# DLRM tower on one core: layer 1 by whole tiles, a last block in two pieces, and smaller edits to the copies

## The chip, the core and the metric

The kernel runs on one core of one Trainium2 chip. The metric is the device time of one execution in microseconds (us). TensorE (PE) does the matmuls and transposes, VectorE (DVE) and ScalarE (ACT) the elementwise work, GpSimd (POOL) here issues gathers, SyncE (SP) issues plain transfers. PSUM is the memory that PE writes its results to, SBUF the one it reads from.

## The reference

512 samples, each with 128 dense values and 26 table ids. All in fp32:

```python
e = jnp.stack([tbl_0[ids[:, 0]], ..., tbl_25[ids[:, 25]]], axis=1)      # 512 x 26 x 128
combined = jnp.concatenate([dense[:, None, :], e], axis=1)              # 512 x 27 x 128
interactions = jnp.einsum('bfd,bgd->bfg', combined, combined)
iu, ju = jnp.triu_indices(27, k=1)
z = jnp.concatenate([dense, interactions[:, iu, ju]], axis=1)           # 128 + 351
h = jnp.concatenate([z, dense], axis=1)                                 # 607
h = jnp.maximum(h @ W_top1 + b_top1, 0.0)                               # 512 wide
h = jnp.maximum(h @ W_top2 + b_top2, 0.0)                               # 256 wide
y = h @ W_top3                                                          # 1 wide
```

Eight tables have 1000 rows, the others 1250, 12500 or 125000.

## The kernel before, in words

The batch is worked in 16 units of 32 samples, 8 blocks of 64 and 4 tiles of 128. There is no loop on the device and no scheduler: each engine has one written stream, and semaphores tie the streams together.

**Gathers.** The 18 large tables are gathered by 72 indirect DMAs, issued one after another by POOL: four for each unit (`rows`, L218) and one for each block, with its last two tables (`rest_rows`, L221). In each block the rest comes last. They set when a unit's rows are there (`rows_in`, `rest_in`).

**One-hot stage.** The 8 small tables (`HOT`) are looked up by matmul. A table is padded to 1024 rows, 8 parts of 128. ACT copies it in the reduced format fp32r (`table_hi`, L259), DVE makes the remainder (`table_lo`, L356), and for each of the 64 parts an engine compares 512 ids with the part's row numbers: DVE in one instruction (L366, 48 parts), ACT in two (`distance` L245, then `one_hot` L250, 16 parts, the 4th and 8th of each table). PE multiplies each part twice, with hi (L488) and lo (L490). After a table ACT copies the PSUM bank to `whole_t` (L267). The first turns of gathered units stand between the tables (`TURN_EARLY`).

**A block.** PE turns each unit with four transposes (L416) into a bank of `turn_ps`, ACT copies it into its place in `features_t` (`place_unit`, L237), a ring of three blocks with 32 slots for each sample. The rest is turned at L423 and placed by DVE (`place_rest`, L350), and DVE also places the small tables' columns (`place_whole`, L342). Then `products` (L447) is one matmul of 28 columns for each of 64 samples, into one of two banks of `gram_ps`. Its wanted entries are copied into `pairs` in 16 copies, 4 by ACT (`pairs_of_act`, L292) and 12 by DVE (`pairs_of_dve`, L385); in the last block they are shared 8 and 8. A copy is of 27x128 or 27x96 elements. DVE then folds the two halves together (`fold`, L395).

**A tile.** When a tile's two blocks are folded, layer 1 is four parts of one dense matmul (`layer1_dense`, L453) and four matmuls over the pairs (`layer1_pairs`, L458; the matmul is fp32, which the profile counts as two, so a part is "x2" and "x8"). Two parts of tile t-1 follow the products of each block of tile t, one ahead of that block's turns and one behind. After the second block come ACT's relu (L301), layer 2 (L466), relu (L306), and after the next block's products layer 3 (L473), result (L310). PE does all of it in the order written, so what stands ahead on PE sets when a turn is made. `TURN_AFTER[n]` names the turns that follow the products of block n: a number is a unit, "r2" is the rest of block 2.

**The end.** After the last block PE finishes layer 1 and layer 2 of tile 2, then layer 1 of tile 3 over four different banks, its layer 2 part by part (L532) as ACT's relus come out, then layer 3 of tile 2 and of tile 3.

## Time and profile before

| | |
|---|---|
| time, median of 3 runs | 129.87 us (129.22 to 130.04) |
| profiled execution, its own time | 129.68 us |
| its span, first to last instruction | 127.9 us |
| mean granted TensorE clock | 0.947 of full |
| busy: PE / DVE / ACT / POOL | 91.5 / 77.2 / 70.7 / 78.2 us |
| POOL's gathers L218, L221 | 68.8 us in 64, 8.5 us in 8 |

The time is 1.8 us more than the span. POOL's busy time is that of its issuing of gathers. No engine is busy through the span, so the chain of waits, not a share, tells what sets the end. Of the clock, 1.0 is 2.4 GHz and 0.5 is 1.2 GHz.

### The profile page before, as it was taken

How to read it: one execution, taken by the hardware profiler on the slowest of the kernel's cores; microseconds unless marked ns; L12 is line 12 of the kernel's file. 1: busy time of each engine (PE TensorE's matmuls, PEld its weight loads, DVE VectorE, ACT ScalarE, POOL GpSimd, SP SyncE). 2: the span in 40 equal slices, each digit the busy share in tenths (PEclk: the TensorE clock that was granted, in tenths of full speed). 3: DMA queues.
4: the chain of work that ended last, by engine and by line, in shares of the span. 5: the costliest groups of instructions: out<-in, count | busy, mean ns of one | idle time of the engine just before them, and what ended most of it. 6: DMA issues, size and time to landing. Idle time of an engine off the chain costs nothing.

```text
span 127.9 us, 3489 instructions
## 1 busy us (share of the span) xinstructions
PE 91.5 (72%) x1468; PEld 75.9 (59%) x1468; DVE 77.2 (60%) x178; ACT 70.7 (55%) x131; POOL 78.2 (61%) x79
## 2 busy tenths in 40 slices
PE   0006899998988799764840898795685957295994
PEld 0003677785855687652740798775675837295991
DVE  0386965878785786199999409639496294180001
ACT  1236928999998997468431308346173362173332
POOL 2378888888888888777787777787878740000000
PEclk9999999999999999998599559999999999859999
DMA  4899997599102121122212122121212120000000
GB/s 93 254 348 415 412 386 219 144 413 380 46 27 64 33 54 41 46 67 50 58 46 56 46 62 62 46 66 42 60 47 62 46 62 8 0 0 5 0 0 0
DMA packets 6533, 13.64 MB, mean 107 GB/s; under 512 B 1907, under 2 KB 2934, under 8 KB 6390
## 3 DMA queue, kind: packets, MB, share of 16 engines
q1 hardware_dynamic: 3254, 7.91, 17.1%
q0 software_dynamic: 2304, 4.72, 13.6%
q10 hardware_dynamic: 960, 0.79, 2.2%
q8 instruction: 11, 0.18, 0.6%
q14 instruction: 4, 0.03, 0.1%
HBM read 13.42 MB, written 0.00 MB: 105 GB/s over the span
## 4 chain that ended last, share of the span: by engine, by line
POOL 59%; issue 19%; PE 13%; DMA 5%; ACT 1%; POOLq 1%; DVE 0%
POOL rows L218 53%; POOL rest_rows L221 6%; PE layer_ps L458 4%; DMA ids_sb<-in_ids 3%; DMA rest_rows<-in_gathered_tables,row_at 2%; PE layer_ps L466 2%; PE turn_ps L458 1%; PE layer_ps L453 1%; PE gram_ps L447 1%; POOLq L183 1%; ACT hidden_t L301 1%; PE rest_ps L458 1%; PE gram_ps L532 1%; PE layer_ps L532 1%; PE gram_ps L473 0%
## 5 line engine op out<-in xcount | busy, mean ns | idle before, releaser
L218 POOL DMA_INDIRECT rows<-in_gathered_tables,row_at x64 | 68.8, 1075 | 23.0 <-issue 19.2
L385 DVE COPY pairs<-gram_ps 27x128 f32<-27x128 f32 (+1 forms) x92 | 32.9, 358 | 20.4 <-PE gram_ps L447 19.2
L488 PE MATMUL gram_ps<-one_hot,table_hi 128*128 128x512 f32 x64 | 28.3, 442 | 13.8 <-DVE one_hot L366 11.3
L490 PE MATMUL gram_ps<-one_hot,table_lo 128*128 128x512 f32 x64 | 27.0, 421 | 0.0
L488 PEld LDWEIGHTS gram_ps<-one_hot,table_hi 128*128 128x128 f32 x64 | 13.1, 205 | 19.2 <-DVE table_lo L356 10.4
L237 ACT COPY features_t<-turn_ps 128x512 f32<-128x512 f32 x16 | 17.0, 1063 | 9.7 <-PE turn_ps L416 9.6
L366 DVE TENSOR_SCALAR one_hot<-hot_ids_sb,row_ids 128x512 fp32r<-128x512 int32 x48 | 20.7, 486 | 2.4 <-PE gram_ps L490 2.4
L292 ACT COPY pairs<-gram_ps 27x128 f32<-27x128 f32 (+1 forms) x36 | 12.5, 348 | 16.1 <-PE gram_ps L447 15.8
L447 PE MATMUL gram_ps<-features_t 128*27 128x28 f32 x1024 | 13.8, 203 | 5.7 <-issue 4.3
L447 PEld LDWEIGHTS gram_ps<-features_t 128*27 128x27 f32 x1024 | 12.0, 113 | 8.2 <-issue 7.7
L458 PE MATMUL layer_ps<-pairs,w_pairs_sb 128*128 128x128 f32 x104 | 15.9, 302 | 1.4 <-DVE pairs L395 1.4
L416 PE MATMUL turn_ps<-ident,rows 128*128 128x128 f32 x64 | 10.4, 287 | 8.2 <-DMA rows<-in_gathered_tables,row_at 7.0
L458 PEld LDWEIGHTS layer_ps<-pairs,w_pairs_sb 128*128 128x128 f32 x104 | 14.9, 220 | 1.7 <-DVE pairs L395 1.7
L490 PEld LDWEIGHTS gram_ps<-one_hot,table_lo 128*128 128x128 f32 x64 | 13.2, 206 | 2.4
L416 PEld LDWEIGHTS turn_ps<-ident,rows 128*128 128x128 f32 x64 | 7.7, 146 | 9.8 <-issue 6.1
L356 DVE TENSOR_TENSOR table_lo<-table_sb,table_hi 128x1024 fp32r<-128x1024 f32 (+1 forms) x9 | 9.9, 1107 | 5.1 <-ACT table_hi L259 5.0
L259 ACT ACTIVATE table_hi<-table_sb 128x1024 fp32r<-128x1024 f32 (+1 forms) x9 | 8.5, 958 | 5.8 <-DMA hot_ids_sb<-in_hot_ids 3.8
L245 ACT ACTIVATE distance<-hot_ids_sb,row_ids 128x512 f32<-128x512 int32 x16 | 11.4, 710 | 0.0
L250 ACT ACTIVATE one_hot<-distance 128x512 fp32r<-128x512 f32 x16 | 10.1, 632 | 1.7 <-PE gram_ps L490 0.4
L221 POOL DMA_INDIRECT rest_rows<-in_gathered_tables,row_at x8 | 8.5, 1067 | 2.4 <-issue 2.4
L466 PE MATMUL layer_ps<-hidden_t,w_sb 128*128 128x128 f32 x48 | 6.1, 281 | 3.9 <-ACT hidden_t L301 3.9
L466 PEld LDWEIGHTS layer_ps<-hidden_t,w_sb 128*128 128x128 f32 x48 | 5.6, 192 | 4.4 <-issue 3.0
(47 smaller groups left out, 66.0 us busy)
## 6 DMA issues: line engine op xcount, KB each, us to landing
table_sb<-in_hot_tables SPq DMA_DIRECT2D x7, 512.0 KB, 7.4
hot_ids_sb<-in_hot_ids SPq DMA_DIRECT2D x8, 256.0 KB, 7.0
rows<-in_gathered_tables,row_at POOLq DMA_INDIRECT x64, 2.8
w_pairs_sb<-in_w_pairs SPq DMA_DIRECT2D x1, 1024.0 KB, 7.7
table_sb<-in_hot_tables ACTq DMA_DIRECT2D x1, 512.0 KB, 3.7
w_dense_sb<-in_w_dense SPq DMA_DIRECT2D x1, 512.0 KB, 5.0
w_sb<-in_w SPq DMA_DIRECT2D x1, 512.0 KB, 8.5
dense_rows<-in_dense ACTq DMA_DIRECT2D x1, 256.0 KB, 6.8
```

The source lines that it names most:

```text
L218: pool.indirect_dma_start(rows[:, 2 * n + h, m, :], None, gathered_tables, bass.IndirectOffsetOnAxis(ap=row_at[:, n, at:at + 1], axis=0)). ...
L221: pool.indirect_dma_start(rest_rows[:, n, :], None, gathered_tables, bass.IndirectOffsetOnAxis(ap=row_at[:, n, GATHERS - 1:GATHERS], axis= ...
L237: act.copy(unit_columns(u), turn_ps[:, u % 2, :].rearrange("p (s b) -> p s b", b=UNIT)).then_inc(placed, 1)
L292: last = act.copy(*pair_block(n, j, k))
L366: nc.vector.tensor_scalar(one_hot[:, i % ring, :], hot_ids_sb[:, n, :], row_ids[:, c:c + 1], None, ALU.is_equal).then_inc(one_hot_dve, 1)
L385: last = nc.vector.tensor_copy(*pair_block(n, j, k))
L416: last = nc.tensor.transpose(turn_ps[:, u % 2, m * P:(m + 1) * P], rows[:, u, m, :], ident[:, :])
L447: last = nc.tensor.matmul(gram_ps[32 * j:32 * j + FEATURES, n % 2, q, 0:2 * COLUMNS], features_t[:, b, 0:FEATURES], features_t[:, b, 0:2 * ...
L458: last = nc.tensor.matmul(at[m], w_pairs_sb[:, i, m * P:(m + 1) * P], pairs[:, t % 2, 0, i, :], start=False, stop=(i == PAIR_PARTS - 1))
L466: last = nc.tensor.matmul(at[m], w2_sb[:, i, m * P:(m + 1) * P], hidden1_t[:, i, :], start=(i == 0), stop=(i == n1 - 1))
L488: nc.tensor.matmul(hot_bank(n), table_hi[:, n % 3, c * dim:(c + 1) * dim], one_hot[:, i % ring, :], start=(c == 0), stop=False)
L490: nc.tensor.matmul(hot_bank(n), table_lo[:, n % 3, c * dim:(c + 1) * dim], one_hot[:, i % ring, :], start=False, stop=(c == HOT_PARTS - 1) ...
```

## The change

- **Whole tiles.** Layer 1 of a tile, all four parts, stands on PE right behind the products and the first turns of the tile's own second block. So it waits there for both folds of that tile. Layer 2 and layer 3 follow the products of the next tile's first block. On ACT the four relus of layer 1 stand behind the second block's placing, and those of layer 2, with the result, behind the pair copies of the next block. Turns that stand behind layer 1 are listed in `TURN_LATER`.
- **Last block in two pieces** (`PIECES` has 9 entries): products, copies and fold of the last 64 samples are done for 32 and 32.
- **Place order.** The transposes of a unit write PSUM at a stride of 16 elements, so that ACT's placing reads 512 elements in a row and writes runs of 16.
- **Pair copies** are 8 by ACT and 8 by DVE in every block.
- **One-hot parts.** ACT makes one of eight (the sixth) and DVE seven. `table_lo` is made in two halves for every table, and PE waits for each half.
- **Gathers.** In each block the rest is gathered first, and its turn stands ahead of the units.
- **The end.** Layer 3 and the result of tile 2 no longer stand there.

PE around block 5, the second of tile 2. The names: `features_t` into `gram_ps` are the products, `rows` into `turn_ps` the turn of a unit, `rest_rows` that of a rest, `pairs` and `whole_t` are layer 1, `hidden_t` with `w_sb` is layer 2. Before, from the products of block 5 to the layer 3 of tile 1 behind those of block 6:

```order
L447 MATMUL gram_ps<-features_t 27x28 x64
L453 MATMUL layer_ps<-whole_t,w_dense_sum 128x128
L458 MATMUL layer_ps<-pairs,w_pairs_sb 128x128 x4
L416 MATMUL turn_ps<-ident,rows 128x128 x4
L423 MATMUL rest_ps<-ident,rest_rows 128x128
L453 MATMUL layer_ps<-whole_t,w_dense_sum 128x128
L458 MATMUL layer_ps<-pairs,w_pairs_sb 128x128 x4
L466 MATMUL layer_ps<-hidden_t,w_sb 128x128 x8
L447 MATMUL gram_ps<-features_t 27x28 x64
L473 MATMUL layer_ps<-hidden_t,columns_sb 1x128 x2
```

And after, the products of block 5 and what follows them up to the first part of layer 1:

```order
L469 MATMUL gram_ps<-features_t 27x28 x64
L443 MATMUL rest_ps<-ident,rest_rows 128x128
L436 MATMUL turn_ps<-ident,rows 128x4x32 x4
L475 MATMUL layer_ps<-whole_t,w_dense_sum 128x128
L480 MATMUL layer_ps<-pairs,w_pairs_sb 128x128 x4
```

The second and third part follow, and then, from the pairs of the fourth part on, with layer 2 and 3 of tile 2 at the end:

```order
L480 MATMUL layer_ps<-pairs,w_pairs_sb 128x128 x4
L436 MATMUL turn_ps<-ident,rows 128x4x32 x4
L469 MATMUL gram_ps<-features_t 27x28 x64
L488 MATMUL layer_ps<-hidden_t,w_sb 128x128 x8
L495 MATMUL layer_ps<-hidden_t,columns_sb 1x128 x2
```

Before, the layer 1 parts behind block 5 are the last two of tile 1; after, all four are of tile 2, and need block 5's own copies and fold. Layer 2 moved from ahead of block 6's products to behind them, and one tile on.

ACT, before, from the pair copies of block 5 to the placings after block 6:

```order
L292 COPY pairs<-gram_ps 27x8x16 x2
L292 COPY pairs<-gram_ps 27x2x3x16 x2
L237 COPY features_t<-turn_ps 128x16x32
L301 ACTIVATE hidden_t<-layer_ps,columns_sb 128x128 x4
L306 ACTIVATE hidden_t<-layer_ps,columns_sb 128x128 x2
L310 ACTIVATE y_row<-layer_ps 1x128
L292 COPY pairs<-gram_ps 27x8x16 x2
L292 COPY pairs<-gram_ps 27x2x3x16 x2
L237 COPY features_t<-turn_ps 128x16x32 x2
```

And after, from the placing of unit 12, behind the pair copies of block 5, to the result of tile 2:

```order
L250 COPY features_t<-turn_ps 128x32x16
L316 ACTIVATE hidden_t<-layer_ps,columns_sb 128x128 x4
L250 COPY features_t<-turn_ps 128x32x16
L307 COPY pairs<-gram_ps 27x8x16 x2
L307 COPY pairs<-gram_ps 27x2x3x16 x2
L307 COPY pairs<-gram_ps 27x8x16 x2
L307 COPY pairs<-gram_ps 27x2x3x16 x2
L321 ACTIVATE hidden_t<-layer_ps,columns_sb 128x128 x2
L325 ACTIVATE y_row<-layer_ps 1x128
```

The relus of layer 2 moved from behind those of layer 1 to behind the next copies, and the last placing of a tile (unit 13 here) now stands behind the relus of layer 1, which wait for layer 1 on PE.

The diff, cut to its core:

```diff
-TURN_EARLY = {1: (0,), 2: (1, "r0"), 3: (2,), 5: (3, "r1"), 6: (4,)}
-
-TURN_AFTER = {0: (5, "r2"), 1: (6, 7, "r3"), 2: (8, 9, "r4"), 3: (10,), 4: (11, "r5", 12), 5: (13, "r6"), 6: (14, 15, "r7"), 7: ()}
-LAYER1_AFTER = ((0, 1), (2, 3))
+TURN_EARLY = {1: ("r0", 0), 2: (1, "r1"), 3: (2,), 5: (3, "r2"), 6: (4,)}
+
+TURN_AFTER = {0: (5,), 1: ("r3", 6), 2: ("r4", 8), 3: (9,), 4: (11,), 5: ("r6", 12), 6: ("r7", 14), 7: (15,), 8: ()}
+TURN_LATER = {0: (), 1: (7,), 2: (), 3: ("r5", 10), 4: (), 5: (13,), 6: (), 7: (), 8: ()}
...
+    whole = [(n * BLOCK, BLOCK) for n in range(7)]
+    return whole + [(7 * BLOCK, UNIT), (7 * BLOCK + UNIT, UNIT)]
...
-    act_share = [i for i, (n, c) in enumerate(hot_list) if c % 4 == 3]
+    act_share = [i for i, (n, c) in enumerate(hot_list) if c == 5]
...
-            return slots[:, first_gathered:first_rest, at:at + UNIT]
+            return features_t[:, at:at + UNIT, first_gathered:first_rest]
+
+        def turned_unit(u):
+
+            return turn_ps[:, u % 2, :].rearrange("p (b s) -> p b s", s=TOGETHER * GROUPS)
...
+            first, size = PIECES[n]
...
+                    pool.indirect_dma_start(rest_rows[:, n, :], None, gathered_tables,
+                                            bass.IndirectOffsetOnAxis(ap=row_at[:, n, GATHERS - 1:GATHERS], axis=0)
+                                            ).then_inc(rest_in[n], 16)
...
-                    for j in ((0,) if n < blocks - 1 else (0, 1)):
+                    for j in (0, 1):
...
-                for n in range(blocks):
-                    t, v = n // tile_blocks, n % tile_blocks
-                    if t >= 2 and v == 0:
-                        results(t - 2, layer3_at)
+                for n, (first, count) in enumerate(PIECES):
+                    t, opens, closes = first // P, first % P == 0, (first + count) % P == 0
                     pairs_of_act(n)
+                    if t >= 1 and opens:
+                        layer2_relu(t - 1, layer2_at)
+                        results(t - 1, layer3_at)
                     for u in units_of(TURN_AFTER[n]):
                         place_unit(u)
-                    if t >= 1 and v == tile_blocks - 1:
-                        layer1_relu(t - 1, layer1_at)
-                        layer2_relu(t - 1, layer2_at)
+                    if closes and t < tiles - 1:
+                        layer1_relu(t, layer1_at)
+                    for u in units_of(TURN_LATER[n]):
+                        place_unit(u)
                 layer1_relu(tiles - 1, last_layer1_at)
                 layer2_relu(tiles - 1, last_layer2_at, range(n2 - 1))
-                results(tiles - 2, layer3_at)
                 results(tiles - 1, last_layer3_at)
...
-                    for j in ((1, 2, 3) if n < blocks - 1 else (2, 3)):
+                    for j in (2, 3):
...
-                        last = nc.tensor.transpose(turn_ps[:, u % 2, m * P:(m + 1) * P], rows[:, u, m, :], ident[:, :])
+                        out = turned_unit(u)[:, :, m * TOGETHER:(m + 1) * TOGETHER].rearrange("p b s -> p s b")
+                        last = nc.tensor.transpose(out, rows[:, u, m, :], ident[:, :])
...
+                    if c % (HOT_PARTS // 2) == 0:
+                        at = 2 * n + c // (HOT_PARTS // 2)
+                        pe.wait_ge(hi_made, at + 1)
+                        pe.wait_ge(lo_made, at + 1)
...
-                for n in range(blocks):
-                    t, v = n // tile_blocks, n % tile_blocks
+                for n, (first, count) in enumerate(PIECES):
+                    t, opens, closes = first // P, first % P == 0, (first + count) % P == 0
                     products(n)
-                    if t >= 2 and v == 0:
-                        layer3(t - 2, layer3_at)
-                    if t == 1 and v == 0:
-                        pe.wait_ge(w_dense_summed, 1)
-                    if t >= 1:
-                        m = LAYER1_AFTER[v][0]
-                        layer1_dense(t - 1, m, layer1_at)
-                        layer1_pairs(t - 1, m, layer1_at)
-                    turn(TURN_AFTER[n])
-                    if t >= 1:
-                        m = LAYER1_AFTER[v][1]
-                        layer1_dense(t - 1, m, layer1_at)
-                        layer1_pairs(t - 1, m, layer1_at)
-                    if t >= 1 and v == tile_blocks - 1:
+                    if t >= 1 and opens:
                         if t >= 2:
 
                             pe.wait_ge(y_out, t - 1)
                         layer2(t - 1, layer2_at)
-
+                        layer3(t - 1, layer3_at)
+                    turn(TURN_AFTER[n])
+                    if closes and t < tiles - 1:
+                        if t == 0:
+                            pe.wait_ge(w_dense_summed, 1)
+                        else:
+
+                            pe.wait_ge(layer1_out, t * n1)
+                        for m in range(n1):
+                            layer1_dense(t, m, layer1_at)
+                            layer1_pairs(t, m, layer1_at)
+                    turn(TURN_LATER[n])
+
+                pe.wait_ge(layer1_out, (tiles - 1) * n1)
```

## Rows read from the trace of the kernel before

**Rows 1.** Page: the chain that ended last, by engine

```profile
POOL 59%; issue 19%; PE 13%; DMA 5%; ACT 1%; POOLq 1%; DVE 0%
```

**Rows 2.** The chain in order of time, last stretch: start us, us, what

```profile
101.97 0.94 POOL rows L218
103.22 2.50 DMA rest_rows<-in_gathered_tables,row_at
...
108.46 2.52 issue
```

**Rows 3.** Groups by line and form: xcount | busy us, mean ns | idle before

```profile
L385 DVE COPY pairs<-gram_ps 27x128 f32<-27x128 f32 x46 | 17.7, 384 | 19.8 <-PE gram_ps L447 19.2
...
L385 DVE COPY pairs<-gram_ps 27x96 f32<-27x96 f32 x46 | 15.3, 332 | 0.6
```

**Rows 4.** Timeline, one-hot stage and first products: start us, us, engine, line [idle before]

```profile
24.04 0.58 ACT L267 ACTIVATE whole_t<-gram_ps 128x512 f32<-128x512 f32 x1
...
35.59 1.23 DVE L356 TENSOR_TENSOR table_lo<-table_sb,table_hi 128x1024 fp32r<-128x1024 f32 x1 [1.01 <-ACT table_hi L259]
...
35.86 1.87 POOL L218 DMA_INDIRECT rows<-in_gathered_tables,row_at  x1 [0.31 <-issue]
...
36.73 2.46 DVE L366 TENSOR_SCALAR one_hot<-hot_ids_sb,row_ids 128x512 fp32r<-128x512 int32 x6
...
50.45 0.39 PE L490 MATMUL gram_ps<-one_hot,table_lo 128*128 128x512 f32 x1
50.67 0.39 PE L488 MATMUL gram_ps<-one_hot,table_hi 128*128 128x512 f32 x1
...
51.90 1.80 PE L447 MATMUL gram_ps<-features_t 128*27 128x28 f32 x128 [0.61 <-issue]
```

**Rows 5.** Timeline, one block at the full clock

```profile
86.27 0.60 PE L416 MATMUL turn_ps<-ident,rows 128*128 128x128 f32 x4
...
86.97 1.02 ACT L237 COPY features_t<-turn_ps 128x512 f32<-128x512 f32 x1 [0.21 <-PE turn_ps L416]
...
90.89 1.64 PE L447 MATMUL gram_ps<-features_t 128*27 128x28 f32 x128 [0.87 <-DVE features_t L350]
...
92.88 1.44 ACT L292 COPY pairs<-gram_ps 27x128 f32<-27x128 f32 x4 [2.82 <-PE gram_ps L447]
```

**Rows 6.** Timeline, the end

```profile
111.44 2.87 ACT L292 COPY pairs<-gram_ps 27x128 f32<-27x128 f32 x8 [5.06 <-PE gram_ps L447]
111.44 2.96 DVE L385 COPY pairs<-gram_ps 27x128 f32<-27x128 f32 x8 [4.43 <-PE gram_ps L447]
...
114.51 0.45 DVE L395 COPY_PREDICATED pairs<-late_sb,pairs 128x256 f32<-128x256 int32 x1
115.38 1.14 ACT L301 ACTIVATE hidden_t<-layer_ps,columns_sb 128x128 f32<-128x128 f32 x4 [1.06 <-PE layer_ps L458]
...
116.66 2.02 PE L466 MATMUL layer_ps<-hidden_t,w_sb 128*128 128x128 f32 x16 [1.32 <-ACT hidden_t L301]
...
118.72 0.62 ACT L306 ACTIVATE hidden_t<-layer_ps,columns_sb 128x128 f32<-128x128 f32 x2 [2.21 <-PE layer_ps L466]
...
119.42 1.06 PE L458 MATMUL layer_ps<-pairs,w_pairs_sb 128*128 128x128 f32 x8
...
122.99 0.39 PE L532 MATMUL layer_ps<-hidden_t,w_sb 128*128 128x128 f32 x2
...
124.87 0.60 PE L473 MATMUL layer_ps<-hidden_t,columns_sb 128*1 128x128 f32 x4
```

**Rows 7.** Windows of 2 us: span, busy of PE, PEld, DVE, ACT, POOL; clock, DMA

```profile
68.00:70.00 2.00, 0.00 (x0) 0.00 (x0) 1.92 (x7) 0.00 (x0) 1.70 (x2) 1.00 0.29 66
...
72.00:74.00 2.00, 2.00 (x10) 2.00 (x11) 0.92 (x2) 0.86 (x1) 1.70 (x2) 0.50 0.28 72
```

**Rows 8.** Timeline, the same layer-1 part and products after that fall

```profile
72.53 1.92 PE L458 MATMUL layer_ps<-pairs,w_pairs_sb 128*128 128x128 f32 x8
...
74.37 1.93 PE L447 MATMUL gram_ps<-features_t 128*27 128x28 f32 x128
```

More of the change, by code:

```diff
@@ L54, in pair_places, with pieces, pieces_through @@
                     yield 32 * k + g, i, None, False
+def pieces():
+    whole = [(n * BLOCK, BLOCK) for n in range(7)]
+    return whole + [(7 * BLOCK, UNIT), (7 * BLOCK + UNIT, UNIT)]
+PIECES = pieces()
+def pieces_through(sample):
+    return sum(first + count <= sample for first, count in PIECES)
 def units_of(turns):
@@ L145, in dlrm_program @@
         first_rest = first_gathered + TOGETHER * GROUPS
-        def split_columns(n):
-            c = HOT_PARTS * dim
-            return [slice(0, c // 2), slice(c // 2, c)] if n == 0 else [slice(0, c)]
-        def pieces_made(n):
-            return sum(len(split_columns(before)) for before in range(n))
         def ring_at(n):
@@ L236, in place_unit @@
                     act.wait_ge(turned, u + 1)
-                    act.copy(unit_columns(u), turn_ps[:, u % 2, :].rearrange("p (s b) -> p s b", b=UNIT)).then_inc(placed, 1)
+                    act.copy(unit_columns(u), turned_unit(u)).then_inc(placed, 1)
                 def one_hot_part(i):
@@ L257, in high_part @@
                         act.wait_ge(one_hot_used, HOT_PARTS * (n - 2))
-                    for own in split_columns(n):
-                        nc.scalar.activation(table_hi[:, n % 3, own], table_sb[:, n % table_ring, own], ACT.Copy).then_inc(hi_made, 1)
+                    for h in range(2):
+                        own = slice(h * half, (h + 1) * half)
+                        if n == 0:
+                            nc.scalar.activation(table_hi[:, n % 3, own], table_sb[:, n % table_ring, own], ACT.Copy).then_inc(hi_made, 1)
+                        elif h == 0:
+                            nc.scalar.activation(table_hi[:, n % 3, :], table_sb[:, n % table_ring, :], ACT.Copy).then_inc(hi_made, 2)
                 def copy_whole(n):
@@ L272, in _ @@
                 for n in range(n_hot):
-                    share = [i for i in act_share if hot_list[i][0] == n]
-                    one_hot_part(share[0])
+                    one_hot_part(act_share[n])
                     if n == 1:
@@ L353, in low_part @@
                 def low_part(n):
-                    for piece, own in enumerate(split_columns(n)):
-                        dve.wait_ge(hi_made, pieces_made(n) + piece + 1)
+                    for h in range(2):
+                        own = slice(h * half, (h + 1) * half)
+                        at = 2 * n + h
+                        dve.wait_ge(hi_made, at + 1)
                         nc.vector.tensor_tensor(table_lo[:, n % 3, own], table_sb[:, n % table_ring, own],
@@ L391, in fold @@
                     dve.wait_ge(pairs_dve, n + 1)
-                    b = n % tile_blocks * BLOCK
-                    both = pairs[:, n // tile_blocks % 2, :, :, b:b + BLOCK]
-                    late = late_sb[:, :].rearrange("p (i o) -> p i o", o=1).broadcast_to([P, PAIR_PARTS, BLOCK])
+                    first, size = PIECES[n]
+                    b = first % P
+                    both = pairs[:, first // P % 2, :, :, b:b + size]
+                    late = late_sb[:, :].rearrange("p (i o) -> p i o", o=1).broadcast_to([P, PAIR_PARTS, size])
                     nc.vector.copy_predicated(both[:, 0], late, both[:, 1]).then_inc(folded, 1)
-                for n in range(blocks):
+                for n in range(len(PIECES)):
                     pairs_of_dve(n)
                     fold(n)
-                    for r in rests_of(TURN_AFTER[n]):
+                    for r in rests_of(TURN_AFTER[n] + TURN_LATER[n]):
                         place_rest(r)
@@ L432, in products @@
                 def products(n):
-                    pe.wait_ge(whole_placed, n + 1)
+                    first, size = PIECES[n]
+                    of = first // BLOCK
+                    pe.wait_ge(whole_placed, of + 1)
                     pe.wait_ge(last_placed, 1)
-                    pe.wait_ge(placed, 2 * n + 2)
-                    pe.wait_ge(rest_placed, n + 1)
+                    pe.wait_ge(placed, (first + size) // UNIT)
+                    pe.wait_ge(rest_placed, of + 1)
                     if n < 2:
@@ L442, in products @@
                         pe.wait_ge(pairs_dve, n - 1)
-                    for q in range(quads):
+                    for q in range(size // 4):
                         for j in range(4):
-                            b = ring_at(n) + q * 4 + j
+                            b = ring_at(of) + first % BLOCK + q * 4 + j
                             last = nc.tensor.matmul(gram_ps[32 * j:32 * j + FEATURES, n % 2, q, 0:2 * COLUMNS],
@@ L479, in _ @@
                         pe.wait_ge(whole_made, n - 1)
-                    if c == 0:
-                        pe.wait_ge(lo_made, pieces_made(n) + 1)
-                    if n == 0 and c == HOT_PARTS // 2:
-                        pe.wait_ge(lo_made, 2)
+                    if c % (HOT_PARTS // 2) == 0:
+                        at = 2 * n + c // (HOT_PARTS // 2)
+                        pe.wait_ge(hi_made, at + 1)
+                        pe.wait_ge(lo_made, at + 1)
                     if i in act_share:
@@ L534, in _ @@
                 last.then_inc(layer2_done, 1)
-                layer3(tiles - 2, layer3_at)
                 pe.wait_ge(layer2_out_dve, 1)
```

16 lines of the change are left out of this document (6 added, 10 removed).

## The prediction

> **What bounds the kernel now.** First the chain of waits by engine: POOL has 59% of the span, "issue" 19% [rows 1]. Read in order of time it is one row of gathers after another, and the last stretch shows their pace, from 101.97 to the next at 103.22: 1.25 us each [rows 2]. The last of 72 gathers has gone out at 103.22 + 0.95 = 104.17, and until then PE, DVE and ACT need only keep up. It lands 2.50 after its start, at 105.7; then come the last products, with a hole of 2.52 us among them, named "issue" [rows 2], and PE with layers 1 to 3. So the end is 104.17 plus a tail of 23.7 us, and the tail holds work that is not about the last samples: two parts and layer 2 of tile 2.
>
> Then the timeline of one block, for what a block costs as a chain. At the full clock the products start at 90.89 and the first pair copies at 92.88, so 1.99 from products to copies; a turn starts at 86.27 and its placing at 86.97, 0.70; the placing takes 1.02 [rows 5]. Eight copies take 2.87 on ACT and 2.96 on DVE [rows 6]; twelve on DVE are 6 x 0.384 + 6 x 0.332 = 4.3 [rows 3]. The last four pair parts of layer 1, 16 matmuls, run from 119.42 to the layer 2 behind them at 122.99: 3.57, so 0.89 a part and 0.22 a matmul. The way from there to the last instruction is 127.9 - 119.42 = 8.48 [rows 6].
>
> **The change part by part.**
>
> *Start of the products.* They start at 51.90 [rows 4]. In the one-hot stage a table now needs seven one-hots from DVE at 2.46 / 6 = 0.41 and the remainder at 1.23 in two halves: 7 x 0.41 + 1.3 = 4.2 us. PE needs 16 matmuls at 0.22 (50.45 to 50.67) and some 0.6 for a turn: 4.2 too [rows 4]. The tables now take about 4.6 (51.90 less 24.04, the copy of the second table, over six tables), with PE waiting for ACT's two-step one-hots. Six tables at 4.3 give 1.7 back: first products at **50.2**. Bounds: nothing gained (51.9), and 2.4 (the 4.2 in full, 49.5).
>
> *A tile as one serial chain.* This is what the new order makes. PE waits in its own order for the tile's second fold, runs all of layer 1, and only then turns the next units; then layer 3 waits for a relu that stands behind ACT's eight copies, and the next turn stands behind layer 3. Durations from [rows 5, 6]:
> - Second block of a tile: products 1.99, DVE's eight copies 2.96, fold 0.45 and 0.1 to start it, 0.05, layer 1 with one dense part ahead of the wait 3.57 + 3 x 0.23 = 4.25, a rest and a turn 0.9, start 0.3: 11.0. Where the next products need the unit turned last (13), ACT's relus of layer 1 (1.14) and the placing (0.6) stand there instead of the turn: 11.8.
> - First block: 1.99, ACT's eight copies 2.87 (layer 2, 2.02, is hidden beside them), relu 0.62, layer 3 0.60, turn 0.7, and 0.3 to 0.6 for placing or start: 7.2 and 7.5.
>
> Tile 0: copies start at 52.2 and DVE is serial, two blocks of 2.96 + 0.55 with a placing of 0.7 between: 59.9. Layer 1 and a turn: 65.1. Tile 1: 65.1 + 7.2 + 11.0 = 83.3. Tile 2: + 7.5 + 11.8 = 102.6. The last tile: + 7.8 = 110.4 for the first piece's products. The products at 102.6 need unit 13, and after its last gather come nine others, so it goes out 11.3 us before 104.17, at 92.9. So POOL no longer sets the end: the chain does, and it reaches unit 15 well behind the last landing at 105.7.
>
> *The last block in two.* Half the products are 1.2 to the copies. Eight copies of half size: 27x128 takes 0.384 and 27x96 0.332 [rows 3], so the 32 elements cost 0.05 and 64 and 48 elements some 0.28 and 0.26: 2.2, taken as 2.3 (bounds 1.5, half of the whole, and 2.96). Unit 15's placing stands behind the copies of the first piece: 110.4 + 1.2 + 2.3 + 0.6 + 0.25 = 114.8. Then 1.2 + 2.3 + 0.55 = 118.8 for the last fold, and the unchanged 8.48: **127.3**, against 127.9. The split earns nothing here, as its two halves are run one after the other with a turn between.
>
> *What is gained at the end.* Two parts, layer 2 and the layer 3 of tile 2 leave the tail (2 x 1.1 + 2.02 + 0.6), and the hole of 2.52 should go: I take it for a wait for instructions, in the midst of a run of matmuls that wait for nothing else, at a place in PE's stream that the change moves; no row proves that. That is in the sum above, since no hole is in it. If one of its size stands in the new tail, + 2.5.
>
> *Place order.* The placing wrote with a stride and read in a row before; now it reads in a row and writes runs of 16. The nearest rows are 0.58 for 512 elements in a row on both sides [rows 4] and 1.02 as it is [rows 5]. I took 0.60; at 1.02 four placings on the chain add 1.7. The transposes take 0.60 for a unit before [rows 5]; I took the same, on the ground that PE's time there is by columns, with a rival below.
>
> *Copies, halves, POOL.* Twelve to eight copies take 1.4 us off DVE in a block and add 1.43 to ACT; both are counted above. A gather that starts during the remainder's 1.23 took 1.87 instead of 0.95 [rows 2, 4]; halves can shorten that, more one-hots on DVE can cost as much. The bounds are POOL 3 us earlier and 3 us later. Neither is on the chain while this runs behind POOL.
>
> *The clock.* At the full clock the sum is no change. But PE now has more and longer rests. The windows show what they do: 68 to 70 us PE is idle and 72 to 74 us it runs at 0.50 [rows 7], and the same layer 1 part takes 1.92 instead of 1.06 [rows 6, 8] while products take 1.93 instead of 1.64 [rows 5, 8]. Before, this fell mostly where POOL set the time, and cost little. After, PE is idle for some 3 us ahead of each of the four layer 1's (the fold ends 5.4 after the products' start, which last 1.64, and a turn and a rest take 0.9), and each layer 1 is on the chain. If two of its four parts run at half, that is 2 x 0.86 = 1.7; if all, with the dense ones 19 matmuls at 0.22 more, 4.1. At 1.7, four times: 6.8. I take the lower part of the span between 0 and 4.1 because the clock came back within a few us before [rows 5, 8]. So the span is 127.3 + 6.8 = **134.1**, and the time 135.9 with the 1.8 around the span. The profiled 129.68 is 0.2 under the median. Upper end, all at half and the placings at 1.02: 127.3 + 16.4 + 1.7 + 1.8 = 147.2.
>
> **The rivals.**
>
> *The clock holds, 129.1* (127.3 + 1.8). For it: the idle stretch that the rows show ahead of a fall was over 2 us without any PE work [rows 7], and turns now break the waits. Then the change is worth nothing, with the start and the placings deciding its sign: 127.4 to 131.
>
> *POOL still sets the end, about 121.7: faster.* It decides if the chain reaches unit 15 before its rows land, which needs it 8 us shorter (113.9 against 105.8), for instance an earlier start by 1 and waits that overlap more than my serial sum has it. Then: landing 105.7, turn 0.1 + 0.7, placing 0.6, start 0.25, 1.2, copies and fold 2.85, 0.05, 8.48: span 119.9. Against it: the layers are 11 and 7 us of chain in a tile of 22.4 us of gathers (18 x 1.25), so the chain gains 4 us a tile on POOL, and still has 8 to go. This is what a serial sum that is too heavy by an eighth turns into; a part of it, a chain shorter by s, gives 129.1 - s.
>
> *The strided transposes are slow, 133 to 141 at the full clock: slower.* One mechanism: PE writes 32 runs of 4 bytes at a stride of 64. No row here shows a matmul that writes with a stride; one costing twice makes a unit 1.2 instead of 0.60, and with 7 turns on the chain 4 us, so 133.1; four times, 12 us, 141. It decides against the change from a cost of one and a half times on. The Trainium skill says in PSUM — Partial Sum Buffer, in the table of "Specifications (TRN2)", that a non-contiguous access pattern slows matmuls significantly, without a factor. By that rule this is the likely case, of the sizes just given; a row for it would be a unit's turn above 0.9 us after the change.
>
> *The change does not do what it says:* ACT's placing stays at 1.02, so that the strided write buys nothing. It is in the range above, 1.7 us.
>
> **How the numbers follow.** Chain with clock falls 0.55, at 135.9, slower. Clock holds 0.20, at 129.1: of that 0.13 within 1%, 0.05 faster, 0.02 slower. POOL sets the end 0.14, faster. Slow transposes 0.11, slower. One per cent, 1.3 us, is about what a measurement of this kernel can tell from no change. Faster 0.19, same 0.13, slower 0.68. The range leaves out the POOL case and the top of the others: it starts at 128.5, with the clock case, and reaches 142.0, the slow transposes at four times and over half of the way from 135.9 to the upper end of the clock's cost.
>
> **What would show it.** The one-hot stage: first products near 50.2. The chain of waits: after some 60 us PE, DVE and ACT in it, not POOL. PE's idle time ahead of each layer 1 ended by the fold; a granted clock near 0.5 in the windows that hold layer 1 in at least two tiles. A turn of 0.60 and a placing of 0.60 at the full clock. The last unit waits for ACT's copies, not for its gather. No row "issue" above 1 us in the tail. I am wrong if the last turns wait for DMA: then the chain kept up, and the time is near 122. I am wrong on the size if the clock stays at 1.0.

## The result and the profile after

The changed kernel takes 135.69 us (134.57 to 136.73, 4 runs), the one before 129.55 (128.45 to 130.04) beside it: ratio 1.046, interval 1.035 to 1.057. The change is 4.6% slower; 135.9 was forecast. The profiled execution has a span of 133.9 us and a mean clock of 0.885 (before 0.947). Some executions on these chips are some per cent longer with the same instructions; the ratios leave them out, the filled and the one-piece kernel have only two and one of the others, and the profiles of five experiments are of such (old order, old place, one-hots, one piece, place), so their ends are not compared by time.

The page of the changed kernel: PE's busy tenths and its clock in 40 slices, then the chain of waits by engine, which answers to [rows 1].

```profile
PE   0006999999999976189985419994729965638992
...
PEclk9999999999999999955999955999595999965589
...
PE 37%; POOL 22%; issue 12%; DVE 12%; ACT 11%; DMA 5%; DVEq 0%; ACTq 0%
```

POOL's share of the chain fell from 59% to 22%, and PE, DVE and ACT hold 60%. The clock has a fall at each of the four layer 1's, and one at block 5's products. The timeline shows the two serial stretches of a tile (start, duration, engine and line, idle time before it and what ended it):

```profile
48.68 1.79 PE L469 MATMUL gram_ps<-features_t 128*27 128x28 f32 x128 [0.62 <-issue]
...
56.60 1.09 PE L436 MATMUL turn_ps<-ident,rows 128*128 128x128 f32 x4 [2.72 <-DMA rows<-in_gathered_tables,row_at]
...
58.76 2.07 PE L480 MATMUL layer_ps<-pairs,w_pairs_sb 128*128 128x128 f32 x8 [0.65 <-DVE pairs L414]
...
65.23 0.60 PE L436 MATMUL turn_ps<-ident,rows 128*128 128x128 f32 x4
...
66.45 0.64 ACT L250 COPY features_t<-turn_ps 128x512 f32<-128x512 f32 x1
...
68.23 2.88 ACT L307 COPY pairs<-gram_ps 27x128 f32<-27x128 f32 x8 [1.14 <-PE gram_ps L469]
...
71.13 0.63 ACT L321 ACTIVATE hidden_t<-layer_ps,columns_sb 128x128 f32<-128x128 f32 x2
...
71.81 0.60 PE L495 MATMUL layer_ps<-hidden_t,columns_sb 128*1 128x128 f32 x4 [1.92 <-ACT hidden_t L321]
...
75.92 0.42 PE L469 MATMUL gram_ps<-features_t 128*27 128x28 f32 x33 [1.89 <-issue]
...
79.98 2.07 PE L480 MATMUL layer_ps<-pairs,w_pairs_sb 128*128 128x128 f32 x8 [2.71 <-DVE pairs L414]
```

The first products start at 48.68 ([rows 4]: 51.90). Layer 1 of tile 0 waits for the fold until 58.76 and ends at 65.23, when the turn behind it starts: 6.47 us where the sum had 4.25. Then the other stretch: ACT's eight copies from 68.23, relu at 71.13, and only then layer 3 at 71.81. At 75.92 stands a hole of 1.89 us in the products of block 3, and layer 1 of tile 1 waits again until 79.98. Behind the first products only unit 6's turn at 56.60 still waits for a gather, and the fold comes after it. That turn takes 1.09: in tile 0 the clock had fallen in the 2.72 us of this wait, ahead of the wait for the fold. The placing is 0.61 to 0.67 over all units ([rows 5]: 1.02), the turn 0.60 at the full clock as before.

The end, which answers to [rows 6]:

```profile
108.40 1.26 PE L469 MATMUL gram_ps<-features_t 128*27 128x28 f32 x128 [1.55 <-issue]
...
115.50 0.73 PE L469 MATMUL gram_ps<-features_t 128*27 128x28 f32 x64 [0.92 <-ACT features_t L250]
...
116.28 2.04 ACT L307 COPY pairs<-gram_ps 27x64 f32<-27x64 f32 x8 [0.99 <-PE gram_ps L469]
116.28 2.13 DVE L403 COPY pairs<-gram_ps 27x64 f32<-27x64 f32 x8 [1.66 <-PE gram_ps L469]
118.35 0.62 ACT L250 COPY features_t<-turn_ps 128x512 f32<-128x512 f32 x1
...
119.17 0.96 PE L469 MATMUL gram_ps<-features_t 128*27 128x28 f32 x64 [2.36 <-DVE pairs L403]
...
122.80 2.08 PE L480 MATMUL layer_ps<-pairs,w_pairs_sb 128*128 128x128 f32 x8 [0.66 <-DVE pairs L414]
...
128.99 0.39 PE L554 MATMUL layer_ps<-hidden_t,w_sb 128*128 128x128 f32 x2
```

Two pieces of 32 samples: eight copies take 2.04 and 2.13, unit 15 is placed behind them at 118.35, the second piece follows at 119.17. The last layer 1 runs from 122.80 to the layer 2 at 128.99, 6.19 us against 3.57, three of its four parts at half the clock. The second piece's products take 0.96 where the first took 0.73, so here too the fall stands ahead of the wait for the fold, behind the idle 2.36 at 119.17. The windows show the clock (columns as in [rows 7]):

```profile
78.00:80.00 2.00, 0.02 (x1) 0.02 (x1) 1.78 (x5) 1.87 (x5) 1.70 (x2) 0.50 0.28 66
80.00:82.00 2.00, 2.00 (x9) 2.00 (x10) 0.00 (x0) 0.00 (x0) 1.39 (x3) 0.50 0.12 35
...
84.00:86.00 2.00, 2.00 (x21) 2.00 (x20) 0.00 (x0) 0.00 (x0) 1.62 (x2) 1.00 0.21 61
...
122.00:124.00 2.00, 1.34 (x6) 1.20 (x6) 0.63 (x3) 0.26 (x2) 0.00 (x0) 0.50 0.00 0
124.00:126.00 2.00, 2.00 (x12) 2.00 (x11) 0.00 (x0) 0.37 (x1) 0.00 (x0) 0.50 0.00 0
126.00:128.00 2.00, 2.00 (x11) 2.00 (x11) 0.00 (x0) 0.37 (x1) 0.00 (x0) 0.50 0.00 0
```

From 78 to 80 us PE is idle, waiting for the fold, and the clock is at 0.50; so is the next window, with layer 1, and from 84 the clock is back at 1.00. At the end the low level lasts until 128, up to the last part of layer 1.

### The profile page after: what moved, and what is told of

Its sections match the earlier page's. It is cut to its first block, busy times and chain, and to the rows that moved or that the text cites. A ratio compares the mean times of both kernels' runs of the same rounds, so it can differ in the third digit from the quotient of the medians.

```text
span 133.9 us, 3517 instructions
## 1 busy us (share of the span) xinstructions
PE 95.6 (71%) x1468; PEld 81.9 (61%) x1468; DVE 71.5 (53%) x174; ACT 65.6 (49%) x151; POOL 79.0 (59%) x79
## 4 chain that ended last, share of the span: by engine, by line
PE 37%; POOL 22%; issue 12%; DVE 12%; ACT 11%; DMA 5%; DVEq 0%; ACTq 0%
POOL rows L234 19%; PE layer_ps L480 14%; PE gram_ps L469 9%; DVE pairs L403 9%; ACT pairs L307 8%; DMA ids_sb<-in_ids 3%; POOL rest_rows L228 3%; PE turn_ps L436 3%; PE turn_ps L480 3%; PE layer_ps L475 2%; DMA rows<-in_gathered_tables,row_at 2%; ACT hidden_t L321 2%; DVE pairs L414 2%; PE gram_ps L512 1%; PE gram_ps L510 1%
## 5 line engine op out<-in xcount | busy, mean ns | idle before, releaser
L403 DVE COPY pairs<-gram_ps 27x128 f32<-27x128 f32 (+3 forms) x72 | 24.1, 335 | 33.8 <-PE gram_ps L469 33.0
L307 ACT COPY pairs<-gram_ps 27x128 f32<-27x128 f32 (+3 forms) x72 | 23.5, 326 | 13.8 <-PE gram_ps L469 13.0
L480 PE MATMUL layer_ps<-pairs,w_pairs_sb 128*128 128x128 f32 x104 | 19.8, 353 | 6.4 <-DVE pairs L414 6.4
L480 PEld LDWEIGHTS layer_ps<-pairs,w_pairs_sb 128*128 128x128 f32 x104 | 18.1, 262 | 7.5 <-DVE pairs L414 7.5
L316 ACT ACTIVATE hidden_t<-layer_ps,columns_sb 128x128 f32<-128x128 f32 x13 | 3.8, 369 | 22.3 <-PE layer_ps L480 22.3
L374 DVE TENSOR_TENSOR table_lo<-table_sb,table_hi 128x512 fp32r<-128x512 f32 x16 | 10.3, 685 | 2.0 <-ACT table_hi L276 1.7
L250 ACT COPY features_t<-turn_ps 128x512 f32<-128x512 f32 x16 | 10.0, 627 | 2.1 <-PE turn_ps L436 2.0
L276 ACT ACTIVATE table_hi<-table_sb 128x1024 fp32r<-128x1024 f32 x7 | 7.4, 1056 | 2.1 <-DMA table_sb<-in_hot_tables 2.1
L263 ACT ACTIVATE one_hot<-distance 128x512 fp32r<-128x512 f32 x8 | 5.1, 632 | 6.5 <-PE gram_ps L512 6.4
L475 PE MATMUL layer_ps<-whole_t,w_dense_sum 128*128 128x128 f32 x26 | 7.0, 362 | 0.0
```

What stands on the lines that cost most here:

```text
L250: act.copy(unit_columns(u), turned_unit(u)).then_inc(placed, 1)
L307: last = act.copy(*pair_block(n, j, k))
L374: nc.vector.tensor_tensor(table_lo[:, n % 3, own], table_sb[:, n % table_ring, own], table_hi[:, n % 3, own].bitcast(F32), ALU.subtract).t ...
L403: last = nc.vector.tensor_copy(*pair_block(n, j, k))
L480: last = nc.tensor.matmul(at[m], w_pairs_sb[:, i, m * P:(m + 1) * P], pairs[:, t % 2, 0, i, :], start=False, stop=(i == PAIR_PARTS - 1))
```

## The experiments

Ratios are to the kernel before on the same chip, with 95% intervals. "Unread" matmuls write to a PSUM bank that nobody reads before it is overwritten, so the output does not change.

### The layers back in their old order, and whole tiles alone

The first takes the changed kernel and restores the turns' table, the places of the layers and one last block; the second takes the kernel before and changes only the places of the layers and the turns around them. The second's core, cut:

```diff
                     products(n)
...
+                    if t >= 1 and opens:
...
                         layer2(t - 1, layer2_at)
-
+                        layer3(t - 1, layer3_at)
+                    turn(TURN_AFTER[n])
+                    if closes and t < tiles - 1:
...
+                        for m in range(n1):
+                            layer1_dense(t, m, layer1_at)
+                            layer1_pairs(t, m, layer1_at)
+                    turn(TURN_LATER[n])
```

> The changed kernel with the layers back in their old places (two layer 1 parts of the tile before behind each block's products, layer 2 behind a tile's second block, layer 3 of tile 2 at the end) and the last block in one piece; place order, pair copies 8 and 8, one-hot parts, halves and rest-first stay. Theory that the whole-tile order is what costs (the serial chain and the clock falls it brings): POOL sets the end again, landing 105.9 + turn 0.7 + placing 0.6 + 0.25 + products 1.99 + 7.5 to the first pair part of the last tile + 8.48 = span 125.4, time about 127, between 126 and 129. Rival, that the smaller edits carry a good part of the loss: above 132.

Measured: 131.3 us, ratio 1.020 (1.004 to 1.037). More than half of the loss is gone (1.046 with the whole change, 1.035 to 1.057; the intervals overlap by a hair), and its chain is POOL's again, 60%. But it is 4 us above the 127 expected and below the rival's 132: something else in the change costs too. The last block in one piece is part of this run, so it does not part the order from the split.

> The kernel before with the whole-tile order alone, blocks of 64 throughout; rests are turned behind the units of their block. Theory that the order is what costs: slower than the changed kernel, which has a start 3.2 us earlier, placings 0.4 us shorter and four pair copies less on DVE in each block: 135.7 + 3.2 + 1.7 + up to 1.4 a tile = 140 to 146. Rival, that the order costs little by itself and another edit is to blame: 131 or less.

Measured: 141.17 us, ratio 1.105 (1.091 to 1.119), as the theory has it. With twelve copies on DVE the wait for the fold is 6.56 us, and layer 1 behind it again starts at half the clock (2.08 for a part):

```profile
56.64 0.39 PE L454 MATMUL layer_ps<-whole_t,w_dense_sum 128*128 128x128 f32 x2
63.59 2.08 PE L459 MATMUL layer_ps<-pairs,w_pairs_sb 128*128 128x128 f32 x8 [6.56 <-DVE pairs L396]
```

Whole tiles alone cost more than the whole change; its other parts give part of it back.

### Filling PE's idle time

```diff
+                def fill(count):
+                    for _ in range(count):
+                        nc.tensor.matmul(layer2_ps[:, 1, P:2 * P], w_dense_sum[:, 0:P], whole_t[:, 0, 0:P], start=True, stop=True)
...
                         layer2(t - 1, layer2_at)
+                        fill(6)
                         layer3(t - 1, layer3_at)
...
+                        fill(10)
                         for m in range(n1):
                             layer1_dense(t, m, layer1_at)
...
+                    if n == len(PIECES) - 2:
+                        fill(8)
```

> The changed kernel with idle stretches of PE filled by matmuls whose results nobody reads: 10 ahead of the wait for the second fold of tiles 0 to 2, 8 ahead of the last piece's products, 6 behind each layer 2 ahead of the wait for its relu. No other work changes. Theory that the clock's falls after idle PE cost some 8 us in the four layer 1's: the layer 1's run at 0.89 us a part, span 125 to 127, time 127 to 129. Rival, that the granted clock follows something else, or that the chain of waits alone makes the loss: 135 or more, with layer 1 still at half.

Measured: 129.59 and 129.65 us (up to 134.26 over four executions), with a clock of 0.985 and 0.987. From 56 matmuls more came back 6 us of 135.69, or some 4 by the kernel before on the same chips: it took 129.55 beside the changed kernel and 128.0 beside this one, so 1.046 became about 1.013. Layer 1 of tile 0, to the turn behind it:

```profile
62.02 1.16 PE L485 MATMUL layer_ps<-pairs,w_pairs_sb 128*128 128x128 f32 x8 [1.44 <-DVE pairs L414]
...
66.36 0.60 PE L436 MATMUL turn_ps<-ident,rows 128*128 128x128 f32 x4
```

and the end:

```profile
112.01 0.73 PE L469 MATMUL gram_ps<-features_t 128*27 128x28 f32 x64 [0.92 <-ACT features_t L250]
...
119.21 1.16 PE L485 MATMUL layer_ps<-pairs,w_pairs_sb 128*128 128x128 f32 x8 [1.57 <-DVE pairs L414]
...
122.89 0.39 PE L563 MATMUL layer_ps<-hidden_t,w_sb 128*128 128x128 f32 x2
```

4.34 us and 3.68 us, against 6.47 and 6.19. The products started at 51.99 here, 3.3 later than in the changed kernel's profile, since unit 4's gather landed late in the one-hot stage. From the first products to the end it is 75.8 us against 85.2; the prediction's sum at the full clock has 77.1. Of the 9.4 us between, 8.0 are the four layer 1's (24.7 us to the turn or layer 2 behind them, here 16.7), and the hole of 1.89 in block 3's products is gone too, since the filling also moved the stream of instructions (below). What the clock takes is shown here by giving it back; the chain itself stays, and the sum at the full clock is no faster than before.

### One-hot parts, in the filled kernel and alone

> The changed kernel with the filling of the earlier run and the one-hot parts shared as before (ACT two of eight), halves kept. The filled kernel took 75.8 us from its first products to the end of its span, at the full clock. Theory that this is fixed and only the start moves, products from about 51.5 to 52: span 127.5, time 129.5, as the filled kernel within 1 us; its start then was 51.99 since a gather for unit 4 came late. Rival, that DVE's seventh part is what makes the start early: 2 us slower than the filled kernel, 131.5.

Measured: 128.69 us, ratio 1.004 (1.000 to 1.008), clock 1.0 in all of 11 runs. Products at 50.58, end 76.1 us later. The seventh part on DVE gives the serial chain nothing. And with the clock at 1.0 throughout, the changed kernel is still no faster than the one before.

The share alone, in the kernel before:

```diff
-    act_share = [i for i, (n, c) in enumerate(hot_list) if c % 4 == 3]
+    act_share = [i for i, (n, c) in enumerate(hot_list) if c == 5]
```

> The kernel before with one change: ACT makes one one-hot part of eight instead of two, DVE seven instead of six. The profile of the run with the old order ended its gathers at 108.05 instead of 104.17, with single gathers of 3.67 us while DVE makes one-hots. Theory that this share slows POOL's gathers and so costs where POOL sets the end: last gather 105.5 to 108, time up by as much, 131 to 133 where before is 129.5. Rival, that chips differ and the share is free for POOL: the earlier start of the products is worth nothing behind POOL, time as before within 1 us.

Measured: 130.34 us, ratio 1.012 (1.007 to 1.017), the last gather out at 105.3 against 104.2. The share costs 1.6 us by the ratio, and its last gather is 1.1 late. The changed kernel shows gathers in the one-hot stage as long as 3.68 us (usual 0.94):

```profile
34.62 3.68 POOL L234 DMA_INDIRECT rows<-in_gathered_tables,row_at  x1 [0.31 <-issue]
38.60 2.09 POOL L234 DMA_INDIRECT rows<-in_gathered_tables,row_at  x1 [0.30 <-issue]
```

With place order and the old share the last gather is out at 101.8 to 102.5 in five profiles, with the new share at 104.3, 105.0, 105.4 and, with the old order, 108.05. One of the five, at 102.47, is the filled kernel with the old share, which keeps the halves and the rest-first order; against the changed kernel's 104.99 and the filled one's 105.37 the share makes POOL some 2.5 to 3 us later there, with one profile of each. Share, halves and rest-first are also what parts the run with the old order (1.020) from the next one (0.986); how these 3.4% divide in time was not tried beyond the share alone, 1.2%.

### Place order and copies

> The kernel before with two changes: transposes in place order (placing 0.62 instead of 1.02) and pair copies 8 and 8. POOL sets the end and both lie ahead of it but for the last placing: theory, 0.4 us faster, no more than a measurement can tell. Rival, that the copies' share moves the chain: ACT's 1.4 us more ahead of the placings delays the last units' turns, up to 1.4 us slower.

Measured: 126.36 us, ratio 0.986 (0.972 to 0.999): faster, by more than the theory had (the rival had it slower). The remainders of DVE stand 4.61 us apart, in this kernel's one-hot stage, where they stood 4.99 apart before:

```profile
35.04 1.23 DVE L360 TENSOR_TENSOR table_lo<-table_sb,table_hi 128x1024 fp32r<-128x1024 f32 x1 [0.64 <-ACT table_hi L263]
...
35.69 1.50 POOL L222 DMA_INDIRECT rows<-in_gathered_tables,row_at  x1 [0.30 <-issue]
...
39.65 1.23 DVE L360 TENSOR_TENSOR table_lo<-table_sb,table_hi 128x1024 fp32r<-128x1024 f32 x1 [1.00 <-ACT table_hi L263]
```

and the last gather is out at 101.97 instead of 104.17. The gather line tells how. In these two kernels a gather that starts during a remainder ends 0.9 us after the remainder's end, here (37.19 after 36.27) as before (37.73 after 36.82, [rows 4]), and 0.94 is what a whole gather takes. So it makes no way while the remainder runs. Before, it started 0.27 into the remainder and lost 0.93; here it starts 0.65 in and loses 0.56. From 30 us on, three gathers of each kernel meet a remainder so.

> The kernel before with the place order alone. The two changes together gave 1.9 us, where 0.4 was expected, and the gathers ended 2.2 us earlier; the remainders in the one-hot stage stood 4.6 us apart instead of 5.0. Theory that this is the place order: ACT places units in that stage and limits it, and the shift moves gathers away from the start of DVE's remainders: 126.5. Rival, that the copies' share did it: as before within 0.7 us, 128 to 129.

Measured: 128.3 us (125.67 to 130.87, 11 runs), ratio 0.992 (0.984 to 1.001), last gather at 102.18, remainders 4.61 apart.

> The kernel before with the pair copies 8 and 8 alone. Theory: no difference within 0.7 us, since POOL sets the end and the last block was 8 and 8 before. Rival, that they carry the 1.9 us of the two changes together: 126.5.

Measured: 128.11 us, ratio 1.001 (0.995 to 1.007), last gather at 103.94, remainders 4.98 apart. So the copies' share is worth nothing behind POOL, and the earlier gathers come with the place order. In time the place order alone stays within the interval of no change; the two together are just outside it.

> The changed kernel with the transposes writing and the placing reading as before. Theory that the placing's 0.4 us is what the place order is worth and strided transposes cost nothing: four placings on the chain, 0.4 each, 137.4, between 136.5 and 138.5. Rival, that the strided PSUM writes cost PE time: faster than 135.

Measured: 137.19 us, ratio 1.063 (1.044 to 1.081), against 1.046 (1.035 to 1.057) with the new place order: the sign agrees, the intervals overlap. The rows decide the rival: with rows written in a run (here) the unit's turn takes the 0.60 that it takes with the stride of 16, only the placing differs:

```profile
86.78 0.60 PE L435 MATMUL turn_ps<-ident,rows 128*128 128x128 f32 x4
...
87.88 1.09 ACT L250 COPY features_t<-turn_ps 128x512 f32<-128x512 f32 x1
```

### The last block in one piece

> The changed kernel with the filling ahead of layer 1 and layer 3, and the last block in one piece instead of two. In the filled kernel the two pieces took from 112.01 to 119.21, 7.2 us from the first piece's products to the first pair part. In one piece both units are placed first, 0.7 + 0.6 more, then 1.99, 2.96 and 0.55: 6.8. Theory that the split is worth nothing in the serial chain: within 1 us of the filled kernel's 129.6. Rival, that it hides the second unit's placing and half of the copies: 2 us slower without it.

Measured: 130.87 us median (128.45 to 131.21, 4 runs); the 128.45 is 1.1 under the filled kernel's 129.59, but on another chip and from a single execution, so the time decides nothing. From the start of layer 3 to the last layer 1 and the layer 2 behind it:

```profile
110.47 0.60 PE L499 MATMUL layer_ps<-hidden_t,columns_sb 128*1 128x128 f32 x4
...
113.91 1.27 PE L468 MATMUL gram_ps<-features_t 128*27 128x28 f32 x128
...
118.78 1.40 PE L484 MATMUL layer_ps<-pairs,w_pairs_sb 128*128 128x128 f32 x8 [2.51 <-DVE pairs L413]
...
124.08 0.39 PE L562 MATMUL layer_ps<-hidden_t,w_sb 128*128 128x128 f32 x2
```

To the first pair part it is 8.31 us in one piece; in two it was 119.21 - 109.80 = 9.41. Up to there the split costs 1.1 us. But behind the longer wait of 2.51 (in two pieces 1.57) the clock fell, and layer 1 took 5.30 us instead of 3.68. To the layer 2 it is 13.61 in one piece and 13.09 in two: what the split costs as a chain it gives back as clock in these two profiles, and its worth in time is open.

### The hole in the last products

```diff
-                    turn(TURN_AFTER[n])
+                    for at in TURN_AFTER[n]:
+                        fill({9: 13, 10: 12}.get(at, 0))
+                        turn((at,))
```

> As the run with place order and copies, with 25 fp32 matmuls that nobody reads put on PE ahead of the turns of units 9 and 10, where PE waits for gathers. They lengthen PE's stream by 100 instructions ahead of the last blocks. Theory that the hole of 2.52 us in the last products is a fetch of instructions at a fixed place in the stream, that this moves it out of a place where it stalls, and that the clock's fall after it goes with it: 2.5 + about 1 less, time 125 to 126.5. Rival, that the hole has another cause: a hole of the same size at the same products, time as without the filling.

Measured: 124.79 us, ratio 0.972 (0.964 to 0.980). The last products without the filling have a hole of 2.31 us:

```profile
105.03 1.09 PE L452 MATMUL gram_ps<-features_t 128*27 128x28 f32 x107
108.43 0.36 PE L452 MATMUL gram_ps<-features_t 128*27 128x28 f32 x21 [2.31 <-issue]
```

and with it none; a hole of 0.99 stands in those of block 6 instead:

```profile
101.01 0.46 PE L452 MATMUL gram_ps<-features_t 128*27 128x28 f32 x35 [0.99 <-issue]
...
106.34 1.26 PE L452 MATMUL gram_ps<-features_t 128*27 128x28 f32 x128 [0.34 <-ACT features_t L241]
...
107.65 2.88 ACT L296 COPY pairs<-gram_ps 27x128 f32<-27x128 f32 x8 [1.52 <-PE gram_ps L452]
...
107.85 1.06 PE L468 MATMUL layer_ps<-pairs,w_pairs_sb 128*128 128x128 f32 x8
...
114.60 1.06 PE L468 MATMUL layer_ps<-pairs,w_pairs_sb 128*128 128x128 f32 x8
```

The hole moved with the count of instructions ahead of it. The traces of all kernels say where such holes stand. Count PE's records in order, matmuls, weight loads and waits: ahead of each hole of over 0.5 us inside the products, whatever the kernel, there are 705, 1473, 2241, 2497 or 2753 of them, give or take one. The steps between are 768, 768, 256 and 256, so all are multiples of 256. The 2.52 before is at 2753, the 1.89 of the changed kernel at 1473, this 0.99 at 2497. Places fixed by count and not by work fit a fetch of instructions in pieces of 256; what PE waits for there no row names. The gain over the run without filling is 1.4% by the ratios, and all its times but one (124.04 to 124.87, and 126.34) lie under the lowest without filling, 125.15. It is less than the 3.5 us expected: the clock of that run's tail was at 1.0 already, and ACT's copies of block 6 came later behind the new hole.

### Layers ahead instead of behind

```diff
-LAYER1_AFTER = ((0, 1), (2, 3))
+LAYER1_AFTER = ((0, 1, 2, 3), ())
...
+                    if t >= 1 and v == 0:
+                        layer1_relu(t - 1, layer1_at)
                     if t >= 1 and v == tile_blocks - 1:
-                        layer1_relu(t - 1, layer1_at)
                         layer2_relu(t - 1, layer2_at)
```

> As the run with filled turns, but with 34 matmuls (17 ahead of units 9 and 10), and all four layer 1 parts of the tile before behind the products of a tile's first block, its relus behind that block's placings, layer 2 behind the second block's products, beside the copies. This is the opposite of waiting for whole tiles: the layers of tile 2 leave the tail without a new wait. Theory: PE's work up to the last products takes 0.7 us longer, then 1.3 + 3.6 to the first pair part and 8.48: span 120.5, time 122 to 123. Rival, that the added parts ahead of the last turns cost as much as they save: 124.8 as the filled-turns run.

Measured: 121.67 us, ratio 0.955 (0.933 to 0.977): faster than both kernels. The run with filled turns, which it builds on, had 0.972 (0.964 to 0.980); these intervals overlap, so what the layers add is read from the rows.

```profile
104.97 1.06 PE L469 MATMUL layer_ps<-pairs,w_pairs_sb 128*128 128x128 f32 x8
...
105.96 1.27 PE L453 MATMUL gram_ps<-features_t 128*27 128x28 f32 x128
106.07 1.14 ACT L305 ACTIVATE hidden_t<-layer_ps,columns_sb 128x128 f32<-128x128 f32 x4 [2.50 <-PE layer_ps L469]
107.28 2.90 ACT L296 COPY pairs<-gram_ps 27x128 f32<-27x128 f32 x8
...
107.35 2.02 PE L477 MATMUL layer_ps<-hidden_t,w_sb 128*128 128x128 f32 x16
...
110.37 0.44 DVE L400 COPY_PREDICATED pairs<-late_sb,pairs 128x256 f32<-128x256 int32 x1
...
110.87 1.16 PE L469 MATMUL layer_ps<-pairs,w_pairs_sb 128*128 128x128 f32 x8 [0.60 <-DVE pairs L400]
```

Layer 1 of tile 2 ends ahead of the last products, its relus run beside them, layer 2 beside the copies, and the first pair part of the last tile waits only for the fold, at 110.87 (114.60 with filled turns, 119.42 in the kernel before). POOL still holds 61% of the chain.

## Why the prediction was right

- **Who sets the end.** Right: the chain of PE, DVE and ACT. The starts of the products were forecast, at the full clock, for tile 1 at 65.1, block 4 at 83.3, block 6 at 102.6; measured 65.76, 86.73, 108.40, growing late by the clock and the hole.
- **The whole-tile order is the cause.** Shown from both sides: alone it makes the kernel before 10.5% slower, and without it (and the split of the last block) the change's 4.6% shrink to 2.0%.
- **The clock.** The mechanism is right and the term a little small: 6.8 us forecast, and over the sum's figures the four layer 1's took 2.2 + 1.9 + 1.7 + 2.6 = 8.4. The filling gave 8.0 back. But the sum had PE idle some 3 us ahead of each fold; that holds for tiles 1 and 2 (2.71 and 2.43), while in tile 0 the clock fell in a wait for a gather and at the end in the wait for the second piece.
- **The start.** 50.2 forecast, 48.68 in the profile; but with the same one-hot stage and fillers behind it, it was 51.99. It hangs on when unit 4's rows land, which the sum left out; the six profiles with this share start from 48.4 to 55.3. The sum also slips: 27.86 less six times 4.3 gives 2.1 back and not 1.7, so 49.8. Against 1.5 less here stand 1.6 more for the clock and 1.9 for a hole (below), and the rest of the chain was some 2 us shorter than its sum, most of it in the last tile: block 6 took 7.10 (7.8 forecast), the first piece 3.67 (4.4), the second 3.63 to layer 1 (4.1). That 135.9 met 135.69 within 0.2 us is luck; the terms are off by more.
- **Holes.** "No row 'issue' above 1 us in the tail" fails by its words: 1.55 stands at 108.40, behind the last gather. It is no hole but the wait for unit 13's placing, which ends at 108.11 and which the sum had. The 2.52 in the last products is gone, as forecast. The sum left out that a hole can stand elsewhere on the chain: 1.89 in the products of block 3.
- **The last block in two.** Eight half copies took 2.04 and 2.13 (2.3 forecast). That the split earns nothing is near what the rows show: 1.1 lost on the way to layer 1, and more than that kept as clock, both in the filled kernel.
- **Placing and transposes.** 0.62 and 0.60, as taken. The rival of slow strided writes is out: 16 elements of stride and the turn did not change. What the Trainium skill says of non-contiguous patterns in PSUM — Partial Sum Buffer, "Specifications (TRN2)", is not borne out by this transpose.
- **Copies, halves, POOL.** "POOL 3 us earlier and 3 us later" held: 105.0 in the changed kernel, 104.17 before. The prediction had neither on the chain. Behind the first products that is so; but up to unit 4's gather POOL is on it (22% of the span), and there late gathers set the start. In the kernel before, where POOL sets the end, the share costs 1.2%.

## What to carry to other kernels

A layer that waits in an engine's order for its own inputs makes one serial chain of three engines; the same layer one block late does not wait, and put as far ahead of the last block as its inputs allow it takes its work out of the tail. Idle time ahead of a long run of matmuls costs twice, as wait and as clock, and unread matmuls in the wait give the second back. When one engine sets the pace, look also at what slows its issuing in an earlier stage: ACT's 0.4 us per placing moved the last gather by 2 us, DVE's seventh one-hot by 1 to 3.

## What was not expected

A gather of 3.68 us, four times the usual, in the one-hot stage of the changed kernel; it started in a remainder and ended at 38.30, as DVE's seven one-hots behind that remainder did (35.32 to 38.18, without a gap). The gather before it ended so too, at 34.31, behind seven one-hots to 34.20. That one-hots can hold a gather is read from this, not tried by itself. And 25 matmuls that do nothing, put where PE waits, made the kernel with place order and copies 1.4% faster: the holes stay at fixed counts of the stream, and the last products had moved away from one.
